# Edge stage of a graph attention kernel: a new order of ScalarE's copies, scalings half a batch later, index copies signalled by semaphores

## Chip, cores and metric

One core of a Trainium2 chip. The metric is the device time of one execution in microseconds (us), the median of several runs.

## The reference

A graph layer over 50,000 nodes of 256 features, then a small feed-forward layer.

```
xn  = layernorm(x)
q,k,v = xn@Wq+bq, xn@Wk+bk, xn@Wv+bv          # 8 heads of 32
s   = sum(q[row]*k[col]) * 32**-0.5            # per edge and head
p   = exp(s - segment_max(s, row)[row])        # softmax over the edges of a row
out = segment_sum(p/denom[row] * v[col], row) @ Wo + bo
x   = x + out
x   = x + ffn(layernorm(x))                    # on the chosen half of the rows
```

The edges are one loop per node (50,000) and 12,500 random ones, sorted by row.

## The kernel before

Four stages follow one another. A dense stage goes over all nodes as if each had only its own loop. A sort, beside it, puts the 12,500 random edges in order of their row. The **edge stage**, the subject here, redoes the nodes that have random edges. The feed-forward stage closes.

In the edge stage each of the 128 partitions owns a run of consecutive sorted edges. A **batch** is four **columns** of it, and a column is one edge on each partition. The loop runs over pairs of batches: `Fori(0, groups)` with `for u in range(2)` inside. One value of u is called a **pass** here; it is pass b = 2i + u. There are 26 passes. Almost every buffer has two halves, chosen by u. In pass b the work on several batches is under way at once:

- GpSimd (POOL) gathers the rows of batch b+2 from the table `hx_t` (`gather`: a copy of the indices, then 8 indirect DMAs), writes back an older batch (`scatter`: copy of indices, 8 indirect DMAs out of `ue` and `nr`), and stores the running softmax state (`keep_heads`: copy, 1 indirect DMA).
- TensorE (PE) transposes the columns of batch b+1 one ahead of need (`e_turn`, 8 small matmuls into `tp_ps`), multiplies each column by the weights (`e_proj`: three products, into `half[0]`, `half[2]`, `half[1]`, 20 matmuls), and takes the attention output of batch b-1 through `woe` (`e_turn_out`, `e_out`).
- ScalarE (ACT) copies out of PSUM: the transposes (`e_turned`, L857), the three products of a column (`e_part`, L864, parts 0 to 2), the turned outputs (`e_out_turned`, L878). It also makes the exponentials (`e_exp`, L882), the f16 heads of gathered rows (`e_split`, L851), the normalised rows (`e_x`, L871 and L873), the deviation (`e_dev`, L886: a square root) and the final scaling (`e_sum`, L892). Exponential and square root each bring a table load.
- VectorE (DVE) multiplies q by k (`e_scores`, L1742, L1747), makes the softmax arguments (`e_soft`, L1755 to L1773), the sums behind the exponentials (`e_sums`, from L1777), the values (`e_values`), adds the projected output to the rows (`e_rows`, L1831), takes statistics (`e_stats`, L1837, L1842), turns them into gain and shift (`e_gain`, L1847 to L1851), and makes the f16 remainders of gathered rows (`e_rest`, L1734).

Each engine runs its list in the written order, and semaphores join the lists. ScalarE's list of one pass, for columns n+4 to n+7 and the first transposes after them, is

```
e_turned(n + 4, 0); e_out_turned(n, m, 0); e_part(n + 4, v, 0, 0); e_exp(b)
...
e_turned(n + 6, 2); e_split(i * 128 + 256, u)
for s in range(3): e_part(n + 6, v, 2, s)
e_dev(b, v); e_turned(n + 7, 3); e_x(n + 4, v)
e_part(n + 7, v, 3, 0); e_part(n + 7, v, 3, 1); e_sum(b, i, v); e_part(n + 7, v, 3, 2)
```

`e_turned(n+1)` thus stands behind all three parts of column n. `e_proj(n+1)` waits for it, and also for the part of column n that leaves the PSUM tile it writes. `e_turn(n+8)` needs VectorE's `e_rest` of that batch. `e_out(k)` needs the PSUM tile that `e_rows` of two columns earlier has read. `e_scores` of a column needs its parts 0 and 1. On GpSimd every copy of indices is followed by `pool.drain()` and then by the indirect DMAs that read it; the sort passes (`scatter_block`, L584 to L589) instead let the copy increment a semaphore and wait for that. `e_soft(b)` waits until the state of pass b-1 (`keep_heads`) has landed; `e_split` waits until the gathers have.

Of the kernel before, what the change touches and what calls it, by code (L numbers as in the profile page):

```python
# [13 lines left out]
ds = bass.ds  # L14
# [12 lines left out]
def gnn_ffn_kernel(nc, x, src, dst, Wq, bq, Wk, bk, Wv, bv, Wo, bo, wr, br, w1, b1, w2, b2, out):  # L27
# [34 lines left out]
    B = 4  # L62
# [13 lines left out]
    with ExitStack() as ctx:  # L76
# [3 lines left out]
        def sem(name):  # L80
            return ctx.enter_context(nc.semaphore(name))

        def pair(name):
            return [sem(f"{name}{u}") for u in range(2)]
# [31 lines left out]
        gi = sb("gi", [P, 2, LC + 8], i32)  # L116
# [297 lines left out]
        e_sd = sem("e_sd")  # L414
        e_gs = sem("e_gs")
        e_u = sem("e_u")
        e_sc = pair("e_sc")
        e_sp = pair("e_sp")
        x_in = sem("x_in")
# [124 lines left out]
        def _(pool):  # L544
# [76 lines left out]
            pool.memset(nr[:, :, :, :], 0.0)  # L621
            pool.drain().then_inc(e_clear, 1)

            def gather(b, u, first=False):
                if not first:
                    pool.wait_ge(e_xr, b - 1)
                pool.tensor_copy(gidx[:, u, :, :], gi[:, :, ds(b * B, B)])
                pool.drain()
                for k in range(B):
                    for s, dest in ((0, hr), (1, hc)):  # L630
                        pool.indirect_dma_start(dest[:, u, k, :], None, hx_t, IDX(ap=gidx[:, u, s, k:k + 1], axis=0),  # L631
                                                bounds_check=table_end, oob_is_err=False)\
                            .then_inc(e_in[u], 16)

            def keep_heads(i, u):

                b = i * 2 + u
                pool.wait_ge(e_v, b * 4 + 4)
                pool.tensor_copy(hidx[:, 1 - u:2 - u], hi_all[:, ds(b, 1)])
                pool.drain()  # L640
                pool.indirect_dma_start(head_t, IDX(ap=hidx[:, 1 - u:2 - u], axis=0), state[:, 1 - u, :], None,
                                        bounds_check=heads_end, oob_is_err=False).then_inc(e_sp[1 - u], 16)

            def scatter(i, u):

                b = i * 2 + u
                pool.wait_ge(e_sc[u], i * 128 + 16)
                pool.wait_ge(e_u, b + 1)
                pool.tensor_copy(sidx[:, u, :], si[:, ds(b * B, B)])
                pool.drain()  # L650
                for k in range(B):
                    for t, s in ((out, ue[:, u, k, :]), (norm_t, nr[:, u, k, :])):
                        pool.indirect_dma_start(t, IDX(ap=sidx[:, u, k:k + 1], axis=0), s, None,
                                                bounds_check=table_end, oob_is_err=False)\
                            .then_inc(e_sc[u], 16)

            for u in range(2):
                gather(u, u, first=True)
            with pool.Fori(0, groups) as i:
                for u in range(2):  # L660
                    gather(i * 2 + (u + 2), u)
                    scatter(i, u)
                    keep_heads(i, u)
            keep_heads(groups, 0)
            for u in range(2):
                scatter(groups, u)


            for u in range(2):
# [59 lines left out]
        def _(act):  # L729
# [2 lines left out]
            act.sem_inc(e_ev, 3)  # L732
            act.sem_inc(e_att, 1)
            act.sem_inc(e_u, 1)
            for k, w in enumerate((Wq, Wk, Wv)):
                act.dma_start(wqkv[:, :, k * D:(k + 1) * D],
                              w.rearrange("(k p) n -> p k n", p=P)).then_inc(w_in, 16)
# [110 lines left out]
            def e_split(at, u):  # L848
                act.wait_ge(e_in[u], at)
                for side, t in enumerate((hr, hc)):  # L850
                    last_ = act.activation(halves[:, u, side, 0, :, :], t[:, u, :, 0:D], ACT.Copy)  # L851
                last_.then_inc(e_hi, 1)

            def e_turned(n, k):
                act.wait_ge(e_tp, n + 1)
                act.wait_ge(e_pj, n * 3 + 3)
                act.activation(htr[:, k % 2, :], tp_ps[k % 2][:, :].bitcast(f16), ACT.Copy).then_inc(e_ht, 1)  # L857

            def e_part(n, u, k, s, first=False):
                ps, a, w = ((half[0], 0, 2 * D), (half[2], 2 * D, 2 * D), (half[1], 4 * D, D + 1))[s]  # L860
                if not first:
                    act.wait_ge(e_v, n - 3)
                act.wait_ge(e_pj, n * 3 + (7 + s))
                act.activation(pc[:, 4 * u + k, a:a + w], ps[:, 0:w], ACT.Copy, scale=1 / WS).then_inc(e_ev, 1)  # L864
# [10 lines left out]
            def e_out_turned(n, m, p):  # L875
                act.wait_ge(e_atp, m + (p + 1))
                act.wait_ge(e_po, n + (2 * p + 2))
                act.activation(att[:, p, :], half[3][:, :], ACT.Copy).then_inc(e_att, 1)  # L878
# [5 lines left out]
            def e_dev(b, v):  # L884
                act.wait_ge(e_var, b + 1)
                act.activation(sd_e[:, :], nr[:, v, :, 1], ACT.Sqrt, bias=eps[:, 0:1]).then_inc(e_sd, 1)  # L886

            def e_sum(b, i, v):
                act.wait_ge(e_gs, b + 1)
                act.wait_ge(e_sc[v], (i + (1 - v)) * 128 + 16)  # L890
                for k in range(B):
                    last_ = act.activation(ue[:, v, k, :], x1e[:, v, k, 0:D], ACT.Identity,  # L892
                                           bias=shift_e[:, k:k + 1], scale=gain_e[:, k:k + 1])
                last_.then_inc(e_u, 1)

            for u in range(2):
                e_split(128, u)
            for k in range(B):
                e_turned(k, k)
                for s in range(3):  # L900
                    e_part(k, 0, k, s, first=True)
            e_x(0, 0, first=True)
            with act.Fori(0, groups) as i:
                for u in range(2):
                    b = i * 2 + u
                    n = i * 8 + 4 * u
                    m = i * 4 + 2 * u
                    v = 1 - u
                    e_turned(n + 4, 0)
                    e_out_turned(n, m, 0)  # L910
                    e_part(n + 4, v, 0, 0)
                    e_exp(b)
                    e_part(n + 4, v, 0, 1)
                    e_part(n + 4, v, 0, 2)
                    e_turned(n + 5, 1)
                    e_out_turned(n, m, 1)
                    for s in range(3):
                        e_part(n + 5, v, 1, s)
                    e_turned(n + 6, 2)
                    e_split(i * 128 + 256, u)  # L920
                    for s in range(3):
                        e_part(n + 6, v, 2, s)
                    e_dev(b, v)
                    e_turned(n + 7, 3)
                    e_x(n + 4, v)
                    e_part(n + 7, v, 3, 0)
                    e_part(n + 7, v, 3, 1)
                    e_sum(b, i, v)
                    e_part(n + 7, v, 3, 2)
            for p in range(2):  # L930
                e_out_turned(groups * 8, groups * 4, p)
            e_dev(groups * 2, 1)
            e_sum(groups * 2, groups, 1)


            act.wait_ge(x_in, 32)
# [341 lines left out]
        def _(dve):  # L1278
# [566 lines left out]
            def e_gain(b, v):  # L1845
                dve.wait_ge(e_sd, b + 1)
                dve.reciprocal(nr[:, v, :, 2], sd_e[:, :])  # L1847
                dve.drain()
                dve.tensor_scalar(gain_e[:, :], nr[:, v, :, 2], 1.0, None, ALU.add)
                dve.scalar_tensor_tensor(shift_e[:, :], nr[:, v, :, 0], -1.0, nr[:, v, :, 2], ALU.mult, ALU.mult)  # L1850
                dve.tensor_tensor(nr[:, v, :, 3], x1e[:, v, :, D], nr[:, v, :, 2], ALU.mult).then_inc(e_gs, 1)  # L1851

            dve.wait_ge(e_clear, 1)
            dve.memset(rst5[:, :, 0], -BIG)
            dve.memset(ex5[:, :, :, 0], 0.0)
            dve.drain()
            for u in range(2):
                e_rest(u, u)
            e_scores(0, 0, range(B))
            with dve.Fori(0, groups) as i:  # L1860
                for u in range(2):
                    b = i * 2 + u
                    n = i * 8 + 4 * u
                    e_soft(b, i, u)
                    e_sums(b, u)
                    e_values(n, i * 4 + 2 * u, u, lambda: e_rows(1 - u, n, range(2)))
                    e_rows(1 - u, n, range(2, B))
                    e_rest(i * 2 + (u + 2), u)
                    e_stats(i, 1 - u)
                    e_scores(n + 4, 1 - u, range(2))  # L1870
                    e_gain(b, 1 - u)
                    e_scores(n + 4, 1 - u, range(2, B))
            e_rows(1, groups * 8, range(B))
            e_stats(groups, 1)
            e_gain(groups * 2, 1)


            dve.wait_ge(x_hi, 1)
# [331 lines left out]
```

## Time and profile before

| quantity | value |
|---|---|
| median of 3 runs | 3307.17 us (3305.04 to 3309.69) |
| the profiled execution | 3309.77 us, span 3308.0 us |
| busy share of the span | PE 78%, DVE 69%, POOL 51%, ACT 50% |
| mean granted clock of TensorE | 0.893 of full speed |
| exponentials of the edge loop, first to last | 1218.7 to 1986.4 us |

The span is the time from the first to the last instruction. Busy shares are means over stages that differ, so the edge loop has to be read by itself. A wait in the trace is put down to the instruction that released it last.

### The profile page before, as it was taken

How to read it: one execution, taken by the hardware profiler on the slowest of the kernel's cores; microseconds unless marked ns; L12 is line 12 of the kernel's file. 1: busy time of each engine (PE TensorE's matmuls, PEld its weight loads, DVE VectorE, ACT ScalarE, POOL GpSimd, SP SyncE). 2: the span in 40 equal slices, each digit the busy share in tenths (PEclk: the TensorE clock that was granted, in tenths of full speed). 3: DMA queues.
4: the chain of work that ended last, by engine and by line, in shares of the span. 5: the costliest groups of instructions: out<-in, count | busy, mean ns of one | idle time of the engine just before them, and what ended most of it. 6: DMA issues, size and time to landing. Idle time of an engine off the chain costs nothing.

```text
span 3308.0 us, 54330 instructions
## 1 busy us (share of the span) xinstructions
PE 2564.9 (78%) x14686; PEld 1597.2 (48%) x14686; DVE 2278.5 (69%) x7222; ACT 1649.5 (50%) x3051; POOL 1686.9 (51%) x1929
## 2 busy tenths in 40 slices
PE   0588388686877558888888884119999999999998
PEld 0122266464655424444444442016766677666676
DVE  7999798888888637777777774555555555555554
ACT  0000288585785536666666663005455544555443
POOL 2677472373750146666566564025555555555553
PEclk9766699797897879999999997559999999999999
DMA  2100176474664411111111100001111111111111
GB/s 61 33 1 1 62 238 239 151 240 162 219 236 166 150 37 44 47 45 51 48 42 50 48 27 23 19 13 41 49 50 48 50 48 48 49 48 48 49 46 39
DMA packets 155519, 253.78 MB, mean 77 GB/s; under 512 B 59392, under 2 KB 112196, under 8 KB 155466
## 3 DMA queue, kind: packets, MB, share of 16 engines
q1 hardware_dynamic: 87208, 158.45, 13.9%
q0 software_dynamic: 63840, 91.29, 10.3%
q10 hardware_dynamic: 4418, 3.42, 0.4%
q8 instruction: 22, 0.36, 0.0%
q14 instruction: 31, 0.25, 0.0%
HBM read 113.60 MB, written 162.11 MB: 83 GB/s over the span
## 4 chain that ended last, share of the span: by engine, by line
PE 61%; DVE 13%; issue 10%; ACT 9%; DVEq 3%; POOL 2%; POOLq 0%; DMA 0%; ACTq 0%; SPq 0%
PE half L1227 23%; PE half L1128 12%; PE sort_ps L1227 8%; PE half L1054 5%; ACT space L804 3%; PE sort_ps L1026 2%; PE sort_ps L1145 2%; PE half L1130 2%; ACT space L857 2%; DVE space L1505 2%; DVE space L1582 1%; PE sort_ps L1143 1%; ACT space L779 1%; DVE space L1553 1%; PE tp_ps L1236 1%
## 5 line engine op out<-in xcount | busy, mean ns | idle before, releaser
L589 POOL DMA_INDIRECT list<-pay_blk,idx_blk x440 | 474.4, 1078 | 191.9 <-issue 96.7
L1128 PE MATMUL half<-wqkv_s,space 128*128 128x512 f16 (+1 forms) x1956 | 450.4, 370 | 144.5 <-ACT space L857 143.4
L1054 PE MATMUL half<-wvoe,space 128*128 128x258 f32 x1564 | 453.2, 417 | 129.2 <-ACT space L793 94.3
L1227 PE MATMUL half<-w2s,space 128*128 128x256 f16 x4704 | 536.7, 273 | 0.0
L1227 PEld LDWEIGHTS half<-w2s,space 128*128 128x128 f16 x4704 | 460.3, 98 | 62.4
L1054 PEld LDWEIGHTS half<-wvoe,space 128*128 128x128 f32 x1564 | 289.5, 206 | 205.6 <-issue 81.5
L1128 PEld LDWEIGHTS half<-wqkv_s,space 128*128 128x128 f16 x1956 | 180.7, 101 | 338.7 <-issue 208.4
L704 POOL DMA_INDIRECT out<-space x196 | 195.8, 999 | 225.3 <-DVE space L2155 180.5
L864 ACT ACTIVATE space<-half 128x512 f32<-128x512 f32 x324 | 170.2, 526 | 247.0 <-PE half L1128 241.8
L967 ACT ACTIVATE space<-half,b1s 128x512 f16<-128x512 f32 x196 | 134.8, 688 | 299.0 <-PE half L1227 291.1
L631 POOL DMA_INDIRECT space<-hx_t,space x224 | 233.9, 1044 | 94.3 <-issue 94.3
L1227 PE MATMUL half<-space,w1s 128*128 128x512 f16 x1176 | 275.1, 384 | 6.7 <-DVE space L2135 3.9
L1227 PE MATMUL sort_ps<-space,w1s 128*128 128x512 f16 x1176 | 269.8, 379 | 0.0
L696 POOL DMA_INDIRECT space<-out,space x196 | 200.6, 1023 | 134.5 <-issue 134.5
L2152 DVE SCALAR_TENSOR_TENSOR space<-half,b2s 128x256 f32<-128x256 f32 x196 | 83.3, 425 | 240.7 <-PE half L1227 240.7
L959 ACT ACTIVATE space<-tp_ps 128x512 f16<-128x512 f32 x98 | 58.4, 597 | 353.1 <-PE tp_ps L1236 353.1
L696 POOL DMA_INDIRECT space<-norm_t,space x196 | 199.7, 1019 | 59.7 <-issue 59.7
L1026 PE MATMUL sort_ps<-space 125*128 125x392 bf16 x500 | 196.2, 453 | 34.4 <-DVE space L1505 24.8
L804 ACT ACTIVATE space<-space 128x256 f32<-128x256 f32 x391 | 200.7, 589 | 34.3 <-DVE space L1600 34.3
L2144 DVE TENSOR_TENSOR space<-sort_ps,space 128x512 f16<-128x512 f32 x196 | 135.5, 692 | 117.1 <-ACT sort_ps L967 117.1
L2144 DVE TENSOR_TENSOR space<-half,space 128x512 f16<-128x512 f32 x196 | 135.5, 692 | 104.8 <-ACT half L967 104.8
L1576 DVE SCALAR_TENSOR_TENSOR space<-half,space 128x258 f32<-128x258 f32 x391 | 174.4, 482 | 46.2 <-PE half L1055 43.6
(493 smaller groups left out, 4957.6 us busy)
## 6 DMA issues: line engine op xcount, KB each, us to landing
hx_t<-space SPq DMA_DIRECT2D x78, 650.0 KB
space<-in_x SPq DMA_DIRECT2D x78, 640.0 KB
out<-space SPq DMA_DIRECT2D x78, 640.0 KB
list<-pay_blk,idx_blk POOLq DMA_INDIRECT x440
out<-space POOLq DMA_INDIRECT x308, 2.4
space<-hx_t,space POOLq DMA_INDIRECT x224
space<-out,space POOLq DMA_INDIRECT x196, 2.8
space<-norm_t,space POOLq DMA_INDIRECT x196, 2.4
```

Source lines behind the costliest of these rows:

```text
L589: pool.indirect_dma_start(lists[k % 2], IDX(ap=idx_blk[0:n, u, c:c + 1], axis=0), pay_blk[0:n, u, c:c + 1], None, bounds_check=list_end, o ...
L631: pool.indirect_dma_start(dest[:, u, k, :], None, hx_t, IDX(ap=gidx[:, u, s, k:k + 1], axis=0), bounds_check=table_end, oob_is_err=False)\
L696: pool.indirect_dma_start(dest, None, t, IDX(ap=fidx[:, b, c:c + 1], axis=0), bounds_check=table_end, oob_is_err=False)\
L704: pool.indirect_dma_start(out, IDX(ap=fidx[:, b, c:c + 1], axis=0), fo[:, b % 2, c, :], None, bounds_check=table_end, oob_is_err=False)\
L804: last_ = act.activation(ub[:, u, k, :], x1[:, u, k, 0:D], ACT.Identity, bias=shift[:, u, k:k + 1], scale=gain[:, u, k:k + 1])
L864: act.activation(pc[:, 4 * u + k, a:a + w], ps[:, 0:w], ACT.Copy, scale=1 / WS).then_inc(e_ev, 1)
L1026: pe.matmul(hist, oh_hi[:, k, :], oh_lo[:, k, :], start=False, stop=False)\
L1054: pe.matmul(ps, ht[:, u, k, c * P:(c + 1) * P], wvoe[:, c, :], start=(c == 0), stop=False)
L1128: last_ = pe.matmul(ps, lhs(p, c), wqkv_s[:, q, c, a:b], start=(k == 0), stop=(k == len(steps) - 1))
L1227: last_ = pe.matmul(ps, lhs(a), rhs(b), start=(n == 0), stop=(n == len(steps) - 1))
L1576: dve.scalar_tensor_tensor(x1[:, u, k, 0:D + 2], half[(q * G + k) % 4][:, 0:D + 2], gate[:, q, 0, k:k + 1], xg[:, q, k, 0:D + 2], ALU.mult ...
L2144: dve.tensor_tensor(fh[:, u, 1, k, :], up_ps[k % 4], fh[:, u, 0, k, :], ALU.subtract)\
```

## The change

ScalarE's list of a pass has another order: `e_turned` of a column stands ahead of the three parts of the column before it, and one more is copied ahead of the loop. `e_exp` comes ahead of part 0 of the first column; `e_dev` moves from behind the third column's parts to between the last column's. `e_sum` of a batch is done a pass later (so one more stands behind the loop), after the first column's parts. `e_gain` moves on VectorE from the end of a pass to between `e_soft` and `e_sums` of the next, with one more wait (on `e_u`). `e_rest` moves ahead of the second two rows, the statistics behind the first scores. On GpSimd the three drains of a pass are replaced by a semaphore on each copy and a wait for it; the scatter of a pass now waits for the `e_sum` of the same pass, where it waited for that of the pass before. Two memsets on VectorE and an increment on ScalarE ahead of the loop start the new order.

```
-                pool.tensor_copy(gidx[:, u, :, :], gi[:, :, ds(b * B, B)])
-                pool.drain()
+                pool.wait_ge(e_idx, copies)
+                pool.sem_inc(aside, 1)
                 for k in range(B):              # 8 gathers
...
+            def indices(b, u):
+                pool.wait_ge(e_xr, b + 1)
+                pool.tensor_copy(gidx[:, u, :, :], gi[:, :, ds(b * B + 2 * B, B)]).then_inc(e_idx, 1)
...
             keep_heads:
-                pool.tensor_copy(hidx[:, 1 - u:2 - u], hi_all[:, ds(b, 1)])
-                pool.drain()
+                pool.tensor_copy(hidx[:, 1 - u:2 - u], hi_all[:, ds(b, 1)]).then_inc(e_hidx, 1)
+                pool.wait_ge(e_hidx, b + 1)
+                pool.sem_inc(aside, 1)
...
-            def scatter(i, u):
+            def scatter_from(i, u, copies):
                 pool.wait_ge(e_sc[u], i * 128 + 16)
-                pool.wait_ge(e_u, b + 1)
-                pool.tensor_copy(sidx[:, u, :], si[:, ds(b * B, B)])
-                pool.drain()
+                pool.tensor_copy(sidx[:, u, :], si[:, ds(b * B, B)]).then_inc(e_idx, 1)
+                pool.wait_ge(e_idx, copies)
+                pool.sem_inc(aside, 1)
+                pool.wait_ge(e_u, b + 2)
+                pool.sem_inc(aside, 1)
...
             e_sum:
-                act.wait_ge(e_sc[v], (i + (1 - v)) * 128 + 16)
+                act.wait_ge(e_sc[v], i * 128 + 16)
...
             ahead of the loop:
+            e_turned(0, 0)
             for k in range(B):
-                e_turned(k, k)
+                e_turned(k + 1, k + 1)
                 for s in range(3):
                     e_part(k, 0, k, s, first=True)
...
             one pass of ScalarE:
-                    e_turned(n + 4, 0)
+                    e_turned(n + 5, 1)
                     e_out_turned(n, m, 0)
-                    e_part(n + 4, v, 0, 0)
                     e_exp(b)
-                    e_part(n + 4, v, 0, 1)
-                    e_part(n + 4, v, 0, 2)
-                    e_turned(n + 5, 1)
+                    for s in range(3):
+                        e_part(n + 4, v, 0, s)
+                    e_sum(b, i, u)
                     e_out_turned(n, m, 1)
+                    e_turned(n + 6, 2)
                     for s in range(3):
                         e_part(n + 5, v, 1, s)
-                    e_turned(n + 6, 2)
                     e_split(i * 128 + 256, u)
+                    e_turned(n + 7, 3)
                     for s in range(3):
                         e_part(n + 6, v, 2, s)
-                    e_dev(b, v)
-                    e_turned(n + 7, 3)
                     e_x(n + 4, v)
+                    e_turned(n + 8, 4)
                     e_part(n + 7, v, 3, 0)
                     e_part(n + 7, v, 3, 1)
-                    e_sum(b, i, v)
+                    e_dev(b, v)
                     e_part(n + 7, v, 3, 2)
+            e_sum(groups * 2, groups, 0)
...
             e_gain:
                 dve.wait_ge(e_sd, b + 1)
                 dve.reciprocal(nr[:, v, :, 2], sd_e[:, :])
+                dve.wait_ge(e_u, b + 1)
+                dve.sem_inc(aside, 1)
...
             one pass of VectorE:
                     e_soft(b, i, u)
+                    e_gain(b, u)
                     e_sums(b, u)
                     e_values(n, i * 4 + 2 * u, u, lambda: e_rows(1 - u, n, range(2)))
+                    e_rest(i * 2 + (u + 2), u)
                     e_rows(1 - u, n, range(2, B))
-                    e_rest(i * 2 + (u + 2), u)
+                    e_scores(n + 4, 1 - u, range(2))
                     e_stats(i, 1 - u)
-                    e_scores(n + 4, 1 - u, range(2))
-                    e_gain(b, 1 - u)
                     e_scores(n + 4, 1 - u, range(2, B))
```

## Rows read from the trace of the kernel before

**Rows 1.** Windows, 25 loop passes: stretch, us, busy by engine, clock, DMA.
```profile
1218.75:1986.41 767.66, 642.63 (x3501) 331.42 (x3500) 565.39 (x1575) 499.65 (x826) 479.48 (x505) 0.94 0.16 45
```

**Rows 2.** Instructions of ScalarE's exponential line: its table loads.
```profile
L882 ACT ACT_TABLE_LOAD  x26: 1283/1283/1283, 1218.7 to 1986.4; - x26
```

**Rows 3.** Waits in the loop: who for whom, us in all, times, longest.
```profile
PE half L1128 <- ACT space L857: 124.8, 50, 2.6
...
DVE space L1777 <- ACT space L882: 76.4, 25, 3.6
DVE space L1742 <- ACT space L864: 66.4, 25, 3.4
...
POOL space L627 <- ACT space L873: 37.7, 18, 2.8
```

**Rows 4.** Timeline, TensorE, one pass: start, us, what, idle before it.
```profile
1446.56 0.38 PE L1128 MATMUL half<-wqkv_s,space 128*128 128x512 f16 x1
...
1450.56 0.61 PE L1109 MATMUL tp_ps<-ident_f,space 128*128 128x128 f16 x8
1453.80 0.39 PE L1128 MATMUL half<-wqkv_s,space 128*128 128x512 f16 x1 [2.63 <-ACT space L857]
...
1461.22 0.39 PE L1128 MATMUL half<-wqkv_s,space 128*128 128x512 f16 x1 [2.37 <-ACT space L857]
...
1466.82 0.60 PE L1143 MATMUL sort_ps<-woe,space 128*128 128x257 f32 x2
```

**Rows 5.** Windows in that pass; third number from the end: granted clock.
```profile
1453.80:1457.90 4.10, 4.10 (x21) 1.97 (x22) 1.46 (x6) 3.08 (x8) 1.86 (x3) 1.00 0.02 0
...
1464.00:1466.70 2.70, 2.70 (x11) 1.23 (x11) 0.81 (x4) 2.03 (x4) 2.09 (x3) 0.62 0.35 93
```

**Rows 6.** Timeline of ScalarE in the same pass.
```profile
1450.10 1.05 ACT L864 ACTIVATE space<-half 128x512 f32<-128x512 f32 x2 [1.02 <-PE half L1128]
1451.16 1.28 ACT L886 ACT_TABLE_LOAD   x1
...
1452.66 1.00 ACT L857 ACTIVATE space<-tp_ps 128x1024 f16<-128x1024 f16 x1
...
1457.84 2.06 ACT L892 ACTIVATE space<-space 128x256 f32<-128x256 f32 x4
```

**Rows 7.** Timeline of VectorE in the same pass.
```profile
1451.26 0.38 DVE L1842 BATCH_NORM_AGGREGATE space<-space 128x2 f32<-128x6 f32 x4
...
1454.24 0.18 DVE L1847 RECIPROCAL space<-space 128x4 f32<-128x4 f32 x1
...
1454.72 0.69 DVE L1742 TENSOR_TENSOR space<-space 128x512 f32<-128x512 f32 x1
...
1462.61 0.19 DVE L1773 TENSOR_TENSOR space<-space 128x32 f32<-128x32 f32 x1
1465.74 0.24 DVE L1777 TENSOR_TENSOR_SCAN space<-space 128x40 f32<-128x40 f32 x1 [2.95 <-ACT space L882]
```

**Rows 8.** Timeline, GpSimd, edge loop: scatters, heads, idle before each.
```profile
1478.20 1.95 POOL L653 DMA_INDIRECT out<-space  x1 [0.30 <-issue]
...
1501.03 1.04 POOL L653 DMA_INDIRECT out<-space  x1 [2.43 <-issue]
...
1514.25 0.98 POOL L641 DMA_INDIRECT head_t<-space  x1 [2.06 <-issue]
```

**Rows 9.** Timeline, GpSimd, sort passes: scatter behind copies that signal a semaphore.
```profile
619.54 1.00 POOL L589 DMA_INDIRECT list<-pay_blk,idx_blk  x1 [0.80 <-POOL pay_blk L585]
```

**Rows 10.** DMA issues: name, queue, count, us to landing.
```profile
head_t<-space POOLq DMA_INDIRECT x27, 2.1
```

**Rows 11.** Timeline of GpSimd ahead of the loop: the second batch's first gather.
```profile
1173.97 1.02 POOL L631 DMA_INDIRECT space<-hx_t,space  x1 [2.66 <-issue]
```

**Rows 12.** Timeline of TensorE ahead of the loop: a column's first product.
```profile
1202.37 0.39 PE L1128 MATMUL half<-wqkv_s,space 128*128 128x512 f16 x1 [0.94 <-ACT space L857]
```

**Rows 13.** Timeline of VectorE where the long scatter of rows 8 falls.
```profile
1478.08 2.35 DVE L1734 TENSOR_TENSOR space<-space 128x1024 f16<-128x1024 f32 x2
```

More of the change, by code:

```diff
@@ L416, in gnn_ffn_kernel @@
         e_u = sem("e_u")
+        e_idx = sem("e_idx")
+        e_hidx = sem("e_hidx")
         e_sc = pair("e_sc")
@@ L622, in _, with gather @@
             pool.drain().then_inc(e_clear, 1)
-            def gather(b, u, first=False):
-                if not first:
-                    pool.wait_ge(e_xr, b - 1)
-                pool.tensor_copy(gidx[:, u, :, :], gi[:, :, ds(b * B, B)])
-                pool.drain()
+            def gather(u, copies):
+                pool.wait_ge(e_idx, copies)
+                pool.sem_inc(aside, 1)
                 for k in range(B):
@@ L657, in _ @@
             for u in range(2):
-                gather(u, u, first=True)
+                pool.tensor_copy(gidx[:, u, :, :], gi[:, :, u * B:u * B + B]).then_inc(e_idx, 1)
+                gather(u, u + 1)
             with pool.Fori(0, groups) as i:
                 for u in range(2):
-                    gather(i * 2 + (u + 2), u)
-                    scatter(i, u)
+                    b = i * 2 + u
+                    indices(b, u)
+                    gather(u, b * 2 + 3)
+                    scatter_from(i, u, b * 2 + 4)
                     keep_heads(i, u)
@@ L665, in _ @@
             for u in range(2):
-                scatter(groups, u)
+                scatter_from(groups, u, groups * 4 + (u + 3))
             for u in range(2):
@@ L734, in _ @@
             act.sem_inc(e_u, 1)
+            act.sem_inc(e_sd, 1)
             for k, w in enumerate((Wq, Wk, Wv)):
@@ L932, in _ @@
             e_dev(groups * 2, 1)
-            e_sum(groups * 2, groups, 1)
+            e_sum(groups * 2 + 1, groups, 1)
             act.wait_ge(x_in, 32)
@@ L1855, in _ @@
             dve.memset(ex5[:, :, :, 0], 0.0)
+            dve.memset(sd_e[:, :], 1.0)
+            dve.memset(x1e[:, 0, :, :], 0.0)
             dve.drain()
@@ L1864, in _ @@
                     e_soft(b, i, u)
+                    e_gain(b, u)
                     e_sums(b, u)
                     e_values(n, i * 4 + 2 * u, u, lambda: e_rows(1 - u, n, range(2)))
+                    e_rest(i * 2 + (u + 2), u)
                     e_rows(1 - u, n, range(2, B))
-                    e_rest(i * 2 + (u + 2), u)
+                    e_scores(n + 4, 1 - u, range(2))
                     e_stats(i, 1 - u)
-                    e_scores(n + 4, 1 - u, range(2))
-                    e_gain(b, 1 - u)
                     e_scores(n + 4, 1 - u, range(2, B))
+            e_gain(groups * 2, 0)
             e_rows(1, groups * 8, range(B))
             e_stats(groups, 1)
-            e_gain(groups * 2, 1)
+            e_gain(groups * 2 + 1, 1)
             dve.wait_ge(x_hi, 1)
```

## The prediction

> **What bounds the kernel now.** Only the edge loop is touched, so I first fixed its pace. The table loads of the exponential come once a pass, 26 of them from 1218.7 to 1986.4 [rows 2]: 767.7 / 25 = 30.71 us a pass. In the window of these 25 passes [rows 1] no engine is full: TensorE is busy 642.6 of 767.7, VectorE 565.4, ScalarE 499.7 and GpSimd 479.5. So the waits come next [rows 3]. TensorE's only large wait is for the copies of transposes, L857, twice a pass: 124.8 / 25 = 5.0 us. VectorE waits 76.4 / 25 = 3.06 us for the exponential and 66.4 / 25 = 2.66 us for a last column's product. GpSimd waits 37.7 / 25 = 1.51 us for the normalised rows. Everything waits for something that waits for TensorE and ScalarE in turn.
>
> The timelines show how. A column's products take 4.00 us (1446.56 to 1450.56), but the next column starts only at 1453.80, and the one after at 1461.22 [rows 4]. On ScalarE the parts of the old column come first (1450.10), then a table load and the square root, and only then the transposes, at 1452.66; the next time the four scalings stand in front, from 1457.84 for 2.06 [rows 6], and TensorE goes on at 1461.22. TensorE needs these transposes before it can begin, and ScalarE needs TensorE's products before it gets to them: a closed loop through two ordered lists. Behind the second stall the products take 1461.22 to 1466.82, 5.60 us, 1.60 more than before [rows 4], and the granted clock there is 0.62 of 2.4 GHz, where it was 1.00 in the column before [rows 5]. So some of it ran at the lower level, 1.2 GHz, and two stalls had gone ahead of it.
>
> **What each engine needs once the waits are gone.** The change breaks that loop, since a column's transposes are now copied before the previous column's parts are wanted; a matmul then waits for what was copied a column earlier. I therefore take the loop's new pace as the largest of the engines' own needs, and check the rings between them.
>
> TensorE: (767.7 - 124.8) / 25 = 25.7, less the 1.6 of slow clock = 24.1 us. VectorE: (767.7 - 76.4 - 66.4) / 25 = 25.0. ScalarE: 499.7 / 25 = 20.0, and its list holds the same work as before.
>
> GpSimd: busy 479.5 / 25 = 19.2 a pass. Its 8 gathers and 8 scatters have 14 pauses of 0.30 inside the groups [rows 8], 4.2 us. Ahead of the first of each group, and of the head store, stands a copy and a drain; the pause is 2.43 before the scatters, 2.06 before the heads [rows 8]. What a semaphore costs in place of a drain is not in the edge loop, but in the sort passes: there a scatter starts 0.80 behind the copy, also straight behind earlier scatters [rows 9]. The bounds are thus 0.30 (a plain pause) and 2.43; I take 0.80, the row of the same form. That gives 19.2 + 4.2 + 3 x 0.80 = 25.8. The second wait that the scatter now has (for the sum) costs 0 when it is met and at most another pause of 0.30; I take 0.1. GpSimd needs 25.9. It is the longest list, by 0.9 over VectorE.
>
> **The other edits.** The four small instructions of `e_gain` took 0.48 us between the scores (1454.24 to 1454.72); they now stand where VectorE sat idle 2.95 us for the exponential (1462.61 to 1465.74) [rows 7]. They are hidden by that wait; they stay inside my 25.0, so no credit is taken. Their new wait, for a sum of the pass before, is met long ago: between 0 and 0.1. Whether the exponential still holds VectorE up depends on the table load. The load at 1451.16 [rows 6] starts while the statistics that its square root needs end only at 1451.64 (1451.26 + 0.38) [rows 7], so a load does not wait for the semaphore. If ScalarE reaches it early, only a short instruction is left and `e_gain` covers it. If it reaches it late, a load of 1.28 [rows 2] stays, less the 0.48 of `e_gain`: 0.8, VectorE at 25.8, still no more than GpSimd. I take the first, since ScalarE has 25.9 - 20.0 = 5.9 us to spare.
>
> The scaling `e_sum` (2.06, [rows 6]) no longer stands before transposes. `e_rest` runs earlier by two row additions, so the first transposes of the next batch get their data sooner; TensorE is to wait there, its spare time of 1.8 us.
>
> Two rings could be longer than the lists. The scatter now waits for the same pass's sum, and the soft stage waits for the state stored behind those scatters. That ring: about eleven small instructions of `e_soft` at 0.19 [rows 7], 2.1; a load and an exponential, 1.6; three parts, 1.6 (two take 1.05, [rows 6]); the sum 2.06; eight scatters at 1.04 + 0.30, and 0.9 for a long one, 11.6; the heads' copy, pause and store, 2.0 [rows 8, 9]; landing 2.1 [rows 10]. Sum 23.1, below 25.9. The other goes through the gathers, which stand behind the scatters and the heads. Behind the sum of pass b come 11.6 and 2.0, a copy and pause of 1.0, eight gathers at 1.34, 10.7, and a landing, for which the nearest row has 2.1: 27.4. `e_split`, which waits for them, stands in pass b+1 behind that pass's sum, 25.9 later, and behind the products of a whole column, 4.00: 29.9. They land 2.5 early.
>
> **A shared port.** One scatter a pass is long: 1.95 instead of 1.04 [rows 8]. It starts at 1478.20, inside VectorE's remainders, L1734: two instructions that begin at 1478.08 and last 2.35 [rows 13]. This extra 0.9 is already in GpSimd's busy time. L1734 now runs earlier in VectorE's list and GpSimd has fewer pauses, so it may meet two DMAs instead of one; between none and two the price is -0.9 to +0.9 a pass, and I take one, as now. The Trainium skill's page "SBUF — State Buffer", section "Who interferes with whom", says that a VectorE instruction with two SBUF inputs contends with a GpSimd instruction that reads SBUF, and that the loser is blocked for the whole instruction. The trace agrees for L1734 (1.95 against 1.04); by that rule each of its two instructions could block a DMA, the sum would come to 3207 and not 3185, and it is one of the rivals below.
>
> **The sum.** 26.0 a pass (25.9 and 0.1 for what doesn't interlock). 25 x (30.71 - 26.0) = 118 us. Ahead of the loop the second batch's first gather waits 2.66 behind its drain [rows 11], so 1.9 less, and three columns each lose a wait of 0.94 for transposes [rows 12], 2.8. Together 4.7. Behind the loop a pass's scalings (2.06) now come before the last outputs, and the last pass's list is shorter by about as much; I leave the end at nothing, within 3 either way. Total 122.5 us: 3309.8 - 122.5 = 3187 for an execution like the profiled one, whose time is its span of 3308.0 and 1.8 around it. It was 2.6 above the median of 3307.2, so the forecast is 3185.
>
> **Rivals.** Each time is 3307.2 - 25 x (30.71 - pace) - 4.7.
> - Pace 25.0, VectorE bounds: the long scatter falls elsewhere, and GpSimd drops by 0.9. For: nothing fixes the two against each other. Against: 25 passes in a row could hardly all miss. 3160.
> - TensorE bounds: the slow clock stays, and a second column takes 1.6 more: 24.1 + 3.2 = 27.3, 3217. For: its spare 1.8 us falls in one place. Against: the column behind a single wait of 2.63 (1453.80 on, [rows 4]) still had a clock of 1.00 [rows 5].
> - The second collision in L1734: 25.9 + 0.9 + 0.1 = 26.9, 3207.
> - A semaphore behind eight indirect DMAs costs what the drain cost. GpSimd needs (767.7 - 37.7) / 25 = 29.2, 3265. Against: [rows 9].
> - Slower: the ring through the sum closes late. The scatters, the heads and the next gathers all stand behind the new wait on GpSimd's queue. It decides from 2.8 us of lateness, and the kernel is slower from 7.8. A column with its old stall (1453.80 to 1461.22, 7.42) and a table load (1.28) ahead of the sum would do it: 23.1 + 8.7 = 31.8, 3330. Against: between the exponential and the sum stand only three parts, of products that TensorE made earlier.
> - The order changes nothing, since ScalarE gets to the transposes as late as before behind the normalised rows: pace 30.7, 3302.
>
> **Chances.** Forecast with paces of 25.6 to 26.6 (3175 to 3200) 0.52; TensorE's clock 0.14; second collision 0.09; VectorE 0.10; drains 0.06; no change 0.04; slower 0.05. The range reaches from half of the 3160 case to just past 3217: 3166 to 3225 holds 0.80. A measurement of this kernel can tell about 0.2%, 6.6 us, from no change: faster 0.91, same 0.04, slower 0.05.
>
> **What would show it.** Exponentials 26.0 us apart. TensorE's waits for L857 all but gone, its granted clock near 1.00, and a wait of under 2 us at L1109 for L1734. GpSimd's pauses of 2.43 and 2.06 down to 0.80, and no wait for L873. VectorE's two waits gone, perhaps a short one at L1755 for the stored state. The prediction is wrong if TensorE still waits for L857 (then the order is at fault), if GpSimd's first pauses stay above 2 (the semaphore), or if GpSimd idles for the sum at L892 (the ring).

## Result, and the profile after

The changed kernel takes 3199.36 us (3191.54 to 3204.25, 4 runs), beside 3306.11 us for the kernel before: ratio 0.9676, with a 95% interval of 0.9651 to 0.9701. The forecast was 3185 us, in a range of 3166 to 3225. The profiled execution took 3196.72 us, with a span of 3195.0.

Some lines have moved: the products are L1142 (were L1128), the copies of transposes L869 (L857), parts L876 (L864), exponential L894 (L882), square root L898 (L886), sum L904 (L892), split L863 (L851), remainders L1748 (L1734), scores L1756 (L1742), soft stage L1769 to L1787 (L1755 to L1773), values L1823, gain L1861 to L1867. Scatters are L661, heads L647; the index copies are L638 (gathers), L654 (scatters) and L644 (heads).

First the pace. The view of the exponential's line gives 26 passes as before; the activations come from 1203.4 to 1869.0.

```profile
L894 ACT ACT_TABLE_LOAD  x26: 1283/1283/1283, 1201.6 to 1866.5; - x26
L894 ACT ACTIVATE space<-space x26: 282/283/285, 1203.4 to 1869.0; 128x96 f32<-128x96 f32 x26
```

That is 665.6 / 25 = 26.62 us a pass; by the activations of the kernel before (1220.0 to 1987.7) it was 30.71. 25 x 4.09 = 102 us of the gain lie here. The window of these 25 passes (columns as in [rows 1]):

```profile
1203.40:1869.00 665.60, 617.85 (x3502) 323.36 (x3502) 558.10 (x1576) 476.64 (x825) 491.22 (x501) 0.97 0.19 52
```

TensorE is less busy than in [rows 1] with the same instructions, as its granted clock is 0.97 of 2.4 GHz in place of 0.94. GpSimd alone is busier: 491.22 against 479.48. Next the waits, around the loop (1180 to 1920):

```profile
ACT space L863 <- DMA space<-hx_t,space: 93.4, 26, 4.3
...
ACT space L894 <- DVE space L1787: 55.4, 26, 4.8
...
DVE space L1769 <- DMA head_t<-space: 47.6, 24, 4.2
PE tp_ps L1123 <- DVE space L1748: 44.6, 26, 2.5
...
POOL space L638 <- ACT space L885: 27.0, 1, 27.0
POOL space L631 <- POOL space L638: 22.6, 26, 0.9
POOL head_t L647 <- POOL space L644: 22.0, 27, 0.8
...
POOL out L661 <- ACT space L904: 7.4, 1, 7.4
```

The large waits of [rows 3] are gone: TensorE's 124.8 us for copies of transposes, VectorE's 76.4 for the exponential and 66.4 for a last column's product (4.4 are left of that in the 25 passes). In their place ScalarE waits for gathers to land, VectorE for the stored state to land, and TensorE for the remainders, which come behind those gathers. Two of these three are GpSimd's own transfers; ScalarE's wait for L1787 is time to spare ahead of the exponential. GpSimd waits for another engine once ahead of the loop (27.0 us) and once behind it (7.4), and else only for its own copies. The chain of work that ended last says the same for a stretch inside the loop, 1400 to 1500; first the kernel before, then the changed one:

```profile
by line: PE half L1128 50.3%; PE sort_ps L1145 8.6%; PE half L1130 7.4%; issue 6.3%; PE sort_ps L1143 6.1%; ACT space L857 5.8%; ACT space L892 4.2%; PE sort_ps L1144 3.0%; PE tp_ps L1109 2.7%; ACT space L864 2.1%; ACT L886 1.7%; PE half L1
```

```profile
by line: issue 32.3%; POOL space L631 29.2%; POOL out L661 16.8%; POOL norm_t L661 16.3%; POOL head_t L647 2.2%; POOL space L644 1.2%; POOL space L654 0.9%; POOL space L638 0.9%; POOLq L668 0.3%; POOLq L627 0.1%; POOLq L644 0.1%; POOLq L655
```

Before, the chain goes through TensorE and ScalarE alone. Now it is GpSimd's alone: one DMA after another, with pauses ("issue") between them. GpSimd's instructions by line over the 25 passes, first the scatters of `out` before, then the changed kernel, then a piece of its timeline:

```profile
L653 POOL DMA_INDIRECT out<-space x100 | 116.8, 1168 | 85.8 <-issue 85.8
```

```profile
L631 POOL DMA_INDIRECT space<-hx_t,space x201 | 215.7, 1073 | 75.4 <-issue 53.7 <-POOL space L638 21.8
L661 POOL DMA_INDIRECT out<-space x100 | 127.9, 1279 | 48.3 <-issue 48.3
L661 POOL DMA_INDIRECT norm_t<-space x100 | 102.4, 1024 | 30.5 <-issue 30.5
L647 POOL DMA_INDIRECT head_t<-space x25 | 24.6, 985 | 20.3 <-POOL space L644 20.3
```

```profile
1506.49 1.05 POOL L661 DMA_INDIRECT out<-space  x1 [1.02 <-issue]
...
1509.15 1.77 POOL L661 DMA_INDIRECT out<-space  x1 [0.31 <-issue]
1511.23 0.98 POOL L661 DMA_INDIRECT norm_t<-space  x1 [0.30 <-issue]
1512.52 1.42 POOL L661 DMA_INDIRECT out<-space  x1 [0.30 <-issue]
...
1518.85 0.98 POOL L647 DMA_INDIRECT head_t<-space  x1 [0.81 <-POOL space L644]
...
1520.91 1.06 POOL L631 DMA_INDIRECT space<-hx_t,space  x1 [0.87 <-POOL space L638]
```

The pauses of 2.43 and 2.06 of [rows 8] are 1.02 and 0.81 now. VectorE in the same stretch:

```profile
1508.85 2.36 DVE L1748 TENSOR_TENSOR space<-space 128x1024 f16<-128x1024 f32 x2 [0.37 <-ACT space L863]
1511.13 0.75 DVE L1845 TENSOR_TENSOR space<-sort_ps,space 128x257 f32<-128x257 f32 x2
1511.80 1.28 DVE L1756 TENSOR_TENSOR space<-space 128x512 f32<-128x512 f32 x2
...
1521.06 0.17 DVE L1769 TENSOR_SCALAR space<-space 128x4 f32<-128x4 f32 x1 [2.11 <-DMA head_t<-space]
...
1522.96 0.19 DVE L1787 TENSOR_TENSOR space<-space 128x32 f32<-128x32 f32 x1
1523.07 0.17 DVE L1861 RECIPROCAL space<-space 128x4 f32<-128x4 f32 x1
...
1523.55 0.23 DVE L1791 TENSOR_TENSOR_SCAN space<-space 128x40 f32<-128x40 f32 x1
```

The DMA of 1.77 starts inside L1748, the one of 1.42 inside L1756: both of these VectorE instructions read two tensors in SBUF. The DMA of 0.98 between them runs beside L1845, which reads one tensor in PSUM and one in SBUF. The gain (from 1523.07) covers the exponential: L1791 follows with no wait, where it had 2.95 in [rows 7]. ScalarE and TensorE:

```profile
1519.16 1.28 ACT L894 ACT_TABLE_LOAD   x1
1523.18 0.28 ACT L894 ACTIVATE space<-space 128x96 f32<-128x96 f32 x1 [2.74 <-DVE space L1787]
```

```profile
1511.27 0.62 PE L1123 MATMUL tp_ps<-ident_f,space 128*128 128x128 f16 x8 [2.43 <-DVE space L1748]
...
1516.61 0.38 PE L1142 MATMUL half<-wqkv_s,space 128*128 128x512 f16 x1
...
1520.61 0.60 PE L1157 MATMUL sort_ps<-woe,space 128*128 128x257 f32 x2
```

The table is loaded ahead of the wait. TensorE has one wait a pass left, and a column takes 4.00 (1516.61 to 1520.61).

Outside the 25 passes: from the first split to the first exponential 39.45 us in place of 47.09; from the last exponential to the end of the last scatter 53.8 (1869.0 to 1922.85) in place of 50.4; the stages that the change doesn't touch took some 7 us less in sum, within what runs of one kernel differ by (3191.5 to 3204.3 for this one). 102 + 7.6 - 3.4 + 7 is the 113 us between the two profiled executions; the medians differ by 107, which is the same sum without the 7.

### The profile page after: what moved, and what is told of

The parts are those of the page before. It is cut to its first block, busy times and chain, and to the rows that moved or that the text cites. A ratio compares the mean times of both kernels' runs of the same rounds, so it can differ in the third digit from the quotient of the medians.

```text
span 3195.0 us, 54458 instructions
## 1 busy us (share of the span) xinstructions
PE 2535.6 (79%) x14686; PEld 1585.6 (50%) x14686; DVE 2268.4 (71%) x7228; ACT 1628.9 (51%) x3056; POOL 1701.0 (53%) x1929
## 3 DMA queue, kind: packets, MB, share of 16 engines
q1 hardware_dynamic: 87208, 158.45, 14.4%
## 4 chain that ended last, share of the span: by engine, by line
PE 41%; POOL 20%; issue 17%; DVE 11%; ACT 6%; DVEq 3%; DMA 1%; POOLq 1%; ACTq 0%; SPq 0%
PE half L1241 24%; PE sort_ps L1241 8%; POOL space L631 7%; PE half L1068 5%; POOL list L591 4%; POOL out L661 3%; POOL norm_t L661 3%; ACT space L816 3%; ACT space L791 2%; DVE space L1596 1%; PE tp_ps L1250 1%; DVE space L1567 1%; PE tp_ps L1054 1%; DVE space L1590 1%; PE half L1142 1%
## 5 line engine op out<-in xcount | busy, mean ns | idle before, releaser
L1068 PE MATMUL half<-wvoe,space 128*128 128x258 f32 x1564 | 446.5, 412 | 129.3 <-ACT space L805 93.0
L1142 PE MATMUL half<-wqkv_s,space 128*128 128x512 f16 (+1 forms) x1956 | 426.5, 355 | 10.8 <-ACT space L869 7.8
L1142 PEld LDWEIGHTS half<-wqkv_s,space 128*128 128x128 f16 x1956 | 176.2, 99 | 182.0 <-issue 43.0
L816 ACT ACTIVATE space<-space 128x256 f32<-128x256 f32 x391 | 200.7, 589 | 36.9 <-DVE space L1614 36.9
L791 ACT ACTIVATE space<-space 128x256 f32<-128x256 f32 x391 | 200.4, 596 | 1.6 <-DVE space L1582 1.6
```

Source lines behind the costliest of these rows:

```text
L791: last_ = act.activation(hx[:, u, k, 0:D], xg[:, q, k, 0:D], ACT.Identity, bias=nmr[:, u, k:k + 1], scale=rs[:, u, k:k + 1])
L816: last_ = act.activation(ub[:, u, k, :], x1[:, u, k, 0:D], ACT.Identity, bias=shift[:, u, k:k + 1], scale=gain[:, u, k:k + 1])
L1068: pe.matmul(ps, ht[:, u, k, c * P:(c + 1) * P], wvoe[:, c, :], start=(c == 0), stop=False)
L1142: last_ = pe.matmul(ps, lhs(p, c), wqkv_s[:, q, c, a:b], start=(k == 0), stop=(k == len(steps) - 1))
```

## The experiments

My theory: GpSimd's ordered list sets the pace, in the changed kernel by itself; in the kernel before, TensorE and ScalarE's closed loop did, with GpSimd's list close under it. The rivals: the order alone or the semaphores alone made the gain; the ring through the stored state or the gathers holds the changed loop; VectorE or TensorE bounds it. Each kernel's pace is read as above, from the first to the last exponential over 25 passes. The first four ran on one chip (kernel before there: 3306.85 us), the other four on another (3305.93).

**The order without the semaphores.** The changed kernel with its three drains a pass back:

```
-                pool.wait_ge(e_idx, copies)
-                pool.sem_inc(aside, 1)
+                pool.drain()      # the same for the copies of scatters and heads
```

> The changed kernel with the three drains of a pass put back on GpSimd, all else as changed. If GpSimd's own list sets the pace of the changed loop (26.6 us a pass), its pauses grow from 0.87, 1.02 and 0.81 to the 1.24, 2.52 and 2.00 that the kernel before had on average: 26.6 + 3.1 = 29.7 us a pass, about 3275 us. If the ring through the sum, the scatters and the stored state sets it, two of the three pauses lie in the ring: about 29, 3260. If TensorE, VectorE or ScalarE set the pace, nothing changes: 26.6, 3199.

Measured: 3290.88 us, ratio 0.9949 [0.9931, 0.9967], pace 30.26. GpSimd's instructions by line:

```profile
L630 POOL DMA_INDIRECT space<-hx_t,space x201 | 221.5, 1102 | 98.3 <-issue 98.3
...
L658 POOL DMA_INDIRECT out<-space x100 | 100.8, 1008 | 90.2 <-issue 90.2
L645 POOL DMA_INDIRECT head_t<-space x25 | 24.6, 984 | 51.5 <-issue 51.5
```

A plain pause between two DMAs is 0.305 (30.5 over the 100 scatters of `norm_t`, in the changed kernel and here). With seven of them a pass taken from the idle time of the gathers and three from that of the `out` scatters, the drains cost (98.3 - 53.4 + 90.2 - 22.9 + 51.5) / 25 = 6.5 us a pass. In the changed kernel the same three pauses are 2.70. That is 3.8 more; the busy time of these lines and the copies is 0.2 less a pass, and 3.6 remain, the distance between the paces. The drains were dearer than expected, and the pace is 0.6 above the 29.7 of the first case. The chain from 1400 to 1500 names GpSimd alone, as in the changed kernel. So the new order by itself takes TensorE's wait for the copies of transposes away, and GpSimd's list, then 30.3 long, holds the loop at almost the old pace; TensorE now waits mostly for the remainders (71.6 us in the 25 passes), which come behind the late gathers.

**The semaphores without the order.** The kernel before, with only the index copies changed:

```
-                pool.tensor_copy(gidx[:, u, :, :], gi[:, :, ds(b * B, B)])
-                pool.drain()
+                pool.tensor_copy(gidx[:, u, :, :], gi[:, :, ds(b * B, B)]).then_inc(e_idx, 1)
+                pool.wait_ge(e_idx, copies)
+                pool.sem_inc(aside, 1)      # scatters and heads likewise
```

> The kernel before with the semaphores on the three index copies of GpSimd and nothing else of the change. If the closed loop of TensorE and ScalarE sets the pace of before, GpSimd only waits 3 us longer for the normalised rows: 30.7 us a pass, 3304 (2 us less ahead of the loop). If GpSimd's drains were on the path as well, the pace falls by up to 3.0: 27.7, 3230.

Measured: 3307.62 us, ratio 1.0002 [0.9991, 1.0014], pace 30.74. The waits of the 25 passes:

```profile
PE half L1133 <- ACT space L862: 124.8, 50, 2.6
POOL space L629 <- ACT space L878: 111.5, 24, 6.4
```

TensorE's wait is that of [rows 3] to the tenth; GpSimd's wait for the normalised rows went from 37.7 to 111.5. The 3 us a pass that GpSimd saves become idle time. The gain is neither part's alone: 0.5% and nothing, but 3.2% together.

**The transposes behind the parts again.** The changed kernel, each `e_turned` back behind the parts of the column before, ahead of the loop too; scalings, square root and semaphores stay:

```
-                    e_turned(n + 5, 1)
+                    e_turned(n + 4, 0)
...
+                    e_turned(n + 5, 1)
                     e_out_turned(n, m, 1)
-                    e_turned(n + 6, 2)
                     for s in range(3):
                         e_part(n + 5, v, 1, s)
+                    e_turned(n + 6, 2)
```

> The changed kernel with each column's transposes copied behind the parts of the column before again, as before the change; scalings, square root, exponential, gain and semaphores stay where the change put them. If the place of the transposes carries the gain, TensorE stalls again at two columns of a pass, about 1 us and 2.6 us, with or without 1.6 us of slow clock: 27.6 to 29.2 us a pass, 3225 to 3265. If it was the scalings and the square root in front of them that stalled TensorE, moving these away was enough: 26.6 to 26.9, 3199 to 3207.

Measured: 3220.68 us, ratio 0.9748 [0.9722, 0.9775], pace 27.30. The wait from 1210 to 1860, and the chain from 1400 to 1500:

```profile
PE half L1141 <- ACT space L869: 71.0, 47, 2.0
```

```profile
by line: PE half L1141 50.2%; PE sort_ps L1158 10.1%; PE half L1143 7.8%; issue 7.1%; PE sort_ps L1156 6.9%; ACT space L869 6.9%; PE tp_ps L1122 3.6%; PE sort_ps L1157 3.4%; PE half L1165 1.7%; ACT space L876 1.4%; ACTq L868 0.3%; ACT L898 
```

The pace lies between the two forecasts. The closed loop of TensorE and ScalarE is back, but small: 71.0 over 23.8 passes is 3.0 us each, no longer 5.0, and the granted clock of the stretch is 1.00. So with the semaphores there, the other moves bring 3.4 of the 4.1 us: 2.0 less waiting, and 1.45 less busy time of TensorE (606.3 in the 25 passes, where [rows 1] had 642.6). GpSimd's list is as long here: 507.4 busy and 175.2 of its own pauses in the 25 passes are 27.3 a pass as well, since its DMAs are longer than in the changed kernel. Which of the two sets this pace can't be told from this run alone. That it is the scalings, the square root and its table load, no longer in front of the transposes, fits [rows 6], but they weren't moved one by one. Going ahead of the parts adds only 0.7 here; a later run shows what GpSimd's list hides of it.

**The heads stored before the scatters,** in the changed kernel:

```
-                    scatter_from(i, u, b * 2 + 4)
                     keep_heads(i, u)
+                    scatter_from(i, u, b * 2 + 4)
```

> The changed kernel with the store of the softmax state ahead of the pass's scatters on GpSimd instead of behind them. GpSimd's list is as long as before, but the ring through the sum, the scatters and the stored state loses the scatters, some 11 us. If GpSimd's list sets the pace: 26.6 us a pass as now, 3199, and VectorE's wait for the stored state goes over to another wait. If the ring sets it, the pace falls to VectorE's own 25: 3160.

Measured: 3194.92 us, ratio 0.9664 [0.9642, 0.9687], pace 26.37. VectorE's wait for the stored state is gone, but ScalarE's for the gathers stays, and TensorE's behind it (window 1205 to 1864):

```profile
ACT space L863 <- DMA space<-hx_t,space: 97.2, 25, 5.7
...
PE tp_ps L1123 <- DVE space L1748: 44.5, 23, 3.6
```

So the 1.9 us a pass that the soft stage waited were an effect of a late list, not a ring that sets the pace; the difference to the changed kernel, 4 us, is no more than the two measurements leave open. GpSimd's list adds up to the pace again: 484.8 busy and 174.1 of pauses over 25 passes are 26.36.

**The index copies on ScalarE.** If GpSimd's list is the bound, taking its three copies and its waits for them away must bring the pace down until the next engine is full:

```
+            def e_gidx(b, u):
+                act.activation(gidx[:, u, :, :], gi[:, :, ds(b * B, B)], ACT.Copy).then_inc(e_aidx, 1)
...
             def e_sum(b, i, v):
...
+                act.activation(sidx[:, v, :], si[:, ds(b * B, B)], ACT.Copy)
...
                     e_split(i * 128 + 256, u)
+                    e_gidx(i * 2 + (u + 4), u)
```

and a third for the heads; GpSimd only waits for the semaphores.

> The changed kernel with the three index copies of a pass done by ScalarE instead of GpSimd (behind the split, in the scaling, and behind it); GpSimd only waits for them. If GpSimd's list sets the pace, it gets shorter by the copies (0.9 us a pass) and most of the pauses behind them (2.7 to about 1.2): 24.3. Then TensorE's 24.1 or VectorE's own need, 25 at most, takes over: 24.3 to 25.0 us a pass, 3140 to 3159 us. If a ring or ScalarE, which gets 0.6 us more to do, sets it: 26.6 or more, 3199 or more.

Measured: 3155.13 us, ratio 0.9542 [0.9524, 0.9560], pace 24.73. This beats both kernels; it is 44 us below the changed one. The chain from 1400 to 1500 and the window of 1210 to 1810:

```profile
by line: DVEq L1765 12.7%; issue 12.4%; DVE space L1762 7.1%; DVE space L1819 6.8%; DVEq L1840 6.4%; DVE space L1767 5.5%; DVE space L1829 5.4%; DVE space L1851 5.3%; DVEq L1768 4.8%; DVEq L1844 4.2%; DVE space L1816 3.9%; DVE space L1857 3
```

```profile
1210.00:1810.00 600.00, 581.20 (x3392) 310.54 (x3390) 540.39 (x1535) 479.06 (x877) 464.31 (x415) 1.00 0.21 57
```

GpSimd has left the chain and VectorE is in it alone ("DVEq" is its sequencer, here in a drain), with TensorE busy 581 of 600 at a clock of 1.00. In the 25 passes VectorE waits 0.9 us for another engine or a DMA, all told, so its list is full, though its busy share is 90%. The others are close: GpSimd idles only 0.3 us a pass beyond its plain pauses, and TensorE is busy 23.9 of 24.7. The prediction had put VectorE's need at 25.0 and TensorE's at 24.1.

**Less for GpSimd to collide with.** The changed kernel with the remainders of one of the two gathered sides left out of the loop (one of the two L1748 a pass; the low parts of the other side are then old ones):

```
-                for side, t in enumerate((hr, hc)):
+                for side, t in enumerate((hr, hc)[0:sides]):      # sides = 1 in the loop
```

> The changed kernel, with VectorE making only one of the two f16 remainders of a pass; the low parts of the columns' rows are then old ones, which is left out of the computation. VectorE has 1.2 us less of two-input work, and VectorE isn't what sets the pace. If GpSimd's list sets it and VectorE's two-input instructions lengthen its DMAs, one long scatter a pass gets shorter: 25.7 to 26.3 us a pass, 3176 to 3191. If the two engines don't meet: 26.6, 3199.

Measured: 3184.48 us, ratio 0.9631 [0.9612, 0.9650], pace 26.07. The chain stays GpSimd's alone; its scatters are shorter:

```profile
L661 POOL DMA_INDIRECT out<-space x100 | 120.7, 1207 | 48.2 <-issue 48.2
L661 POOL DMA_INDIRECT norm_t<-space x100 | 98.6, 986 | 30.5 <-issue 30.5
```

VectorE wasn't the bound, and yet 1.2 us less of its work bring the pace down by 0.55. GpSimd's instructions sum to (120.7 + 98.6 + 215.1 + 24.6 + 19.6 for the copies) / 25 = 19.14 us a pass, against 19.69 by the same sum in the changed kernel: 0.55 as well, while its pauses are the same. But it is another DMA that got shorter than the one expected. GpSimd, then VectorE:

```profile
1511.17 1.83 POOL L661 DMA_INDIRECT out<-space  x1 [0.30 <-issue]
```

```profile
1510.92 1.23 DVE L1748 TENSOR_TENSOR space<-space 128x1024 f16<-128x1024 f32 x1 [0.42 <-ACT space L863]
```

The L1748 that is left still lengthens a DMA in 24 of 25 passes, where it was 25. The long ones that start inside L1756 went from 22 to 1: without the other L1748, L1756 comes earlier against GpSimd's list, and a DMA starts in it with little of it left (0.12 us on average, 0.36 in the changed kernel).

**The old place of the transposes with a short GpSimd list.** The kernel with the index copies on ScalarE, and the `e_turned` edit of above:

```
-                    e_turned(n + 5, 1)
+                    e_turned(n + 4, 0)      # and so on for the other columns
```

> The kernel with the index copies on ScalarE and, besides, the transposes copied behind the parts again. With the copies on GpSimd the old place of the transposes gave 27.3 us a pass; there TensorE's stalls (3.1 on 24.1) and GpSimd's list (27.3) were equally long. If TensorE's stalls set that pace, it stays at 27.0 to 27.5: 3210 to 3222, and the place of the transposes is worth 2 to 3 us a pass once GpSimd is out of the way. If GpSimd's list set it: 24.3 to 25.5, 3140 to 3171.

Measured: 3230.82 us, ratio 0.9773 [0.9754, 0.9793], pace 27.69. Its waits from 1215 to 1900:

```profile
PE half L1147 <- ACT space L870: 78.6, 74, 2.0
POOL space L632 <- ACT space L886: 70.9, 24, 3.0
```

GpSimd now waits 2.9 us a pass for the normalised rows, so it can't be the bound, and TensorE waits 3.2 for the copies. The pace is a little above the 27.0 to 27.5 expected: the chain from 1400 to 1500 now goes through the scaling too (L906, 6.4%), and two of the index copies stand right before and behind it. Against the 24.73 of the same kernel with early transposes, their place is worth 3.0 us a pass here, 76 us in all. In the changed kernel only 0.7 a pass, 21 us, can be seen of it.

**Both, heads first and copies on ScalarE:**

```
-                    scatter_from(i, u, 0)
                     keep_heads(i, u)
+                    scatter_from(i, u, 0)
```

> The kernel with the index copies on ScalarE and the store of the softmax state ahead of the scatters. If the lists alone set the pace, as with the copies on ScalarE alone, 24.3 to 25.0: 3140 to 3159. If the ring through the stored state is what is left once GpSimd's list is short, this kernel is faster than the one without it by 0.3 us a pass or more, 8 us or more.

Measured: 3156.56 us, ratio 0.9542 [0.9522, 0.9563], pace 24.72: no change from the kernel without it, so the stored state doesn't hold this loop either.

## Why the prediction was right, and where it was off

**What bounds the loop.** The closed loop of TensorE and ScalarE before, GpSimd's list after: right. The chain from 1400 to 1500 shows it: before, it is TensorE's and ScalarE's, and a shorter list of GpSimd changed nothing; in the changed kernel it is GpSimd's alone, and when its copies and its waits for them were taken away, the pace fell by 1.9 us, until VectorE's list was full. It was right too that VectorE comes next.

**The size of GpSimd's list: the term that was off.** I had 19.2 busy, 4.2 of plain pauses, 3 x 0.80 and 0.1 for a second wait, 25.9, and took 26.0. Measured: 491.22 / 25 = 19.65, 14 x 0.305 = 4.27, and 0.87 + 1.02 + 0.81 = 2.70, in all 26.62. 25 x 0.62 is 15.5 us; the median lies 14.4 above the forecast. Of the 0.62, some 0.47 are more busy time, nearly all of it longer DMAs: the scatters of `out` grew from a mean of 1168 ns to 1279, 4 x 0.11 = 0.44 a pass. I had counted one collision a pass and kept its price, where there were several already (below). Some 0.2 are pauses: the semaphore cost what [rows 9] showed (0.81) where there was one wait, 0.87 at the gathers, and 1.02 where the second wait, for the sum, stands behind the first. The row shown in [rows 9] follows a long idle time and so doesn't bear out "straight behind earlier scatters"; the next one in that trace, at 625.52, does, with 0.79 behind four scatters.

**The collisions.** Over the 25 passes 86 of GpSimd's 425 indirect DMAs took over 1.15 us, and each of the 86 starts inside a VectorE instruction that reads two tensors in SBUF: 25 inside L1748, 22 inside L1756, 39 inside the values (L1810 to L1823). Of the 33 that start inside L1845, which reads one of its two from PSUM, none took over 1.01. In the kernel before it was 72 of 429, 21 of them inside L1734 and 25 inside L1742. So the second collision is with the scores and was there before; what grew is its price. Counted above 1.0 us a DMA, the collisions with the remainders cost 0.76 us a pass (0.59 before), with the scores 0.39 (0.26), with the products for the values 0.32 (0.12). The rival had put its 0.9 on the second L1748, which isn't what happened; the sum by it, 3207, was 8 us too high, mine 14 too low. The rule of the Trainium skill that the prediction cites (page "SBUF — State Buffer", section "Who interferes with whom"), that a VectorE instruction with two SBUF inputs contends with a GpSimd instruction that reads SBUF, agrees with these counts: all 86 long DMAs start inside such an instruction.

**The hidden edits.** The gain covers the exponential, the table load comes early, and no engine waits for the gain's sum: as forecast. TensorE's one wait is for the remainders, 44.6 / 26 = 1.7 us a pass, under the 2 that I named. Its granted clock rose to 0.97, not quite to the 1.00 that I named: it is busy 24.7 us a pass, 0.6 over the 24.1, which costs nothing under a list of 26.6. The second slow column of a rival didn't come.

**The rings.** GpSimd never waits for the sum inside the loop, and the stored state arrives 1.9 us a pass late without setting the pace. The slower rival didn't happen. One reading was wrong: the gathers were to land 2.5 us early, and ScalarE waits 90.5 / 25 = 3.6 us a pass for them. I had let the scatters start right behind the sum; in the trace a sum ends at 1526.67, and GpSimd, still at its gathers, starts the scatters at 1532.81. That is its own list again, not a ring.

**Drains.** The rival in which semaphores cost what drains cost gave GpSimd 29.2 and 3265 us. With drains back the list is 30.3 and the kernel takes 3290.9: the drains were dearer than in the trace of before, where GpSimd had idled ahead of one of them.

**Ahead and behind.** 7.6 us were saved ahead of the loop (forecast 4.7), and 3.4 lost behind it (forecast 0 within 3): the last batch's scatter waits 7.4 for the last sum. Together 0.5 short of the forecast.

## What to carry to other kernels

When no engine is full, two closed lists may be nearly equally long; then each half of a change measures nothing alone, and its parts must be judged together or with the other list out of the way. Once a stall is removed, sum every engine's own ordered list, its fixed pauses between DMAs and its waits for its own copies included, since a list that is busy only three quarters of the time can be the bound. Small copies that a DMA-issuing engine makes for itself can be cheap in busy time but dear in order (here 0.9 us a pass, and 2.7 of pauses behind them); it is worth trying whether an engine with spare time can make them.

## What the hardware showed that I had not expected

A drain ahead of an indirect DMA has no fixed cost. GpSimd's timeline of the kernel with the drains back, then two lines of the kernel before:

```profile
1511.87 0.98 POOL L645 DMA_INDIRECT head_t<-space  x1 [2.01 <-issue]
...
1514.84 1.06 POOL L630 DMA_INDIRECT space<-hx_t,space  x1 [1.78 <-issue]
...
1528.83 1.04 POOL L658 DMA_INDIRECT out<-space  x1 [2.65 <-issue]
```

```profile
1517.32 0.19 POOL L627 COPY space<-gi 128x8 int32 x1 [2.08 <-ACT space L873]
1518.44 1.06 POOL L631 DMA_INDIRECT space<-hx_t,space  x1 [0.93 <-issue]
```

It is 1.78 behind a single head store, 2.01 behind eight scatters and 2.65 behind eight gathers; in the kernel before it was 0.93 for a gather that came after 2.08 us of idleness. What the drain waits for, no run here separates. The semaphore's pause in these places is 0.81 to 1.02.

VectorE instructions that read two SBUF tensors lengthen an indirect DMA of GpSimd that starts inside them, and the more, the more of the instruction is left. Over the 25 passes of the changed kernel a DMA that starts inside L1748 (two of 1.2 us) takes 1.71 us on average, with 0.94 of the instruction left; inside L1756 (0.65 each) 1.21, with 0.36 left; inside those on 256 elements (0.42 each) 1.01 to 1.10, at most 1.22. Where VectorE is idle, or in a short instruction or one that reads one SBUF tensor, it takes 0.98 to 1.07.
